# One PSUM bank for the cross attention's maxima, and the second group behind the values

### What does this kernel compute?

```python
def _attention(x, cond, wq, wk, wv, wo, bo):
    q = (x @ wq).reshape(B, Sq, N_HEADS, D_HEAD)
    k = (cond @ wk).reshape(B, Sk, N_HEADS, D_HEAD)
    v = (cond @ wv).reshape(B, Sk, N_HEADS, D_HEAD)
    attn = jnp.einsum('bqhd,bkhd->bhqk', q, k) * D_HEAD ** (-0.5)
    attn = jax.nn.softmax(attn, axis=-1)
    out = jnp.einsum('bhqk,bkhd->bqhd', attn, v).reshape(B, Sq, N_HEADS * D_HEAD)
    return out @ wo + bo

h = _layernorm(x, g1, b1)
x = _attention(h, h, wq1, wk1, wv1, wo1, bo1) + x
h = _layernorm(x, g2, b2)
x = _attention(h, cond, wq2, wk2, wv2, wo2, bo2) + x
h = _layernorm(x, g3, b3)
a, gate = jnp.split(h @ w_ff1 + b_ff1, 2, axis=-1)
return a * gelu(gate) @ w_ff2 + b_ff2 + x
```

### What does the change do?

The cross attention's `mx_banks` has one bank, the one the self attention uses. The groups of a tile become separate steps, and in a tile with two the second one's matmul is issued behind the tile's value matmuls; VectorE's order stays as it was. Group n now waits until group n - 1 has been reduced. The second bank is used for nothing else there. The first pair's groups, made at the end of the self attention by `maxima(CROSS, ...)`, use the one bank too, and there several groups follow each other directly.

```diff
-        mx_banks = {SELF: mx_ps[0:1], CROSS: mx_ps}
+        mx_banks = {SELF: mx_ps[0:1], CROSS: mx_ps[0:1]}
...
                 if not catching:
                     for k in range(n0, n1):
-                        steps[k].append(("mx", (nxt, share(k - n0, n1 - n0))))
+                        for n in share(k - n0, n1 - n0):
+                            steps[k].append(("mx", (nxt, range(n, n + 1))))
...
-                        after = []
+                        after, asked = [], False
                         for what, arg in steps[t]:
...
-                            if what == "mx":
+                            if what == "mx" and st is CROSS and asked:
+                                after.append((what, arg))
+                            elif what == "mx":
                                 maxima(st, *arg)
+                                asked = True
...
                         values(pr, t)
                         for what, arg in after:
+                            if what == "mx":
+                                maxima(st, *arg)
+                                continue
                             if what != "out":
                                 prep_free(nxt.g + 1)
```

### What did one profiled run look like?

How to read it: one execution, slowest core, us unless ns; L and a number is a source line. 1 busy time by engine, 2 the same in 40 slices (tenths; PEclk the granted TensorE clock), 3 DMA queues, 4 the chain that set the end, 5 groups by cost and what they waited for, 6 DMA issues and landing times.

```text
span 1892.5 us, 32407 instructions
## 1 busy us (share of the span) xinstructions
PE 1860.3 (98%) x9436; PEld 1515.1 (80%) x9436; DVE 1473.6 (78%) x2902; ACT 1324.5 (70%) x2784; POOL 287.3 (15%) x327
## 2 busy tenths in 40 slices
PE   7999999999999999999999999999999999999998
PEld 6888888778778777777777788777787877778777
DVE  5777777778878787878787878787878787877765
ACT  3788888666676667666667666766776676767773
POOL 1433333210100010001000100010001000101011
PEclk9999999999999999999999999999999999999999
DMA  4000000010000000000000000000000000000000
GB/s 124 1 2 1 0 0 1 1 30 1 1 14 1 1 1 14 1 1 1 15 1 1 1 14 1 1 1 15 1 1 1 14 1 1 1 1 1 1 1 23
DMA packets 97006, 14.17 MB, mean 7 GB/s; under 512 B 88976, under 2 KB 96016, under 8 KB 96848
## 3 DMA queue, kind: packets, MB, share of 16 engines
q1 hardware_dynamic: 94240, 11.90, 4.3%
q10 hardware_dynamic: 2608, 0.34, 0.2%
HBM read 10.89 MB, written 1.05 MB: 6 GB/s over the span
## 4 chain that ended last, share of the span: by engine, by line
PE 94%; DVE 3%; issue 2%; DMA 1%; ACT 0%; SPq 0%; POOL 0%; DVEq 0%; ACTq 0%
PE bank L1316 12%; PE bank L1317 11%; PE bank L1333 11%; PE bank L1318 11%; PE bank L1336 11%; PE bank L1334 11%; PE bank L1289 10%; PE bank L1249 6%; PE bank L1104 2%; PE bank L1105 2%; PE bank L1106 2%; PE bank L1285 2%; DVE p_lo L956 1%; DVE mxp L937 1%; PE bank L1480 1%
## 5 line engine op out<-in xcount | busy, mean ns | idle before, releaser
L679 ACT ACTIVATE p<-bank 128x512 f32<-128x512 f32 (+1 forms) x960 | 581.4, 606 | 273.2 <-PE bank L1318 273.0
L937 DVE TENSOR_REDUCE mxp<-bank 128x1 f32<-128x400 f32 (+1 forms) x1024 | 562.1, 571 | 192.7 <-PE bank L1289 175.0
L956 DVE TENSOR_TENSOR p_lo<-p,p_hi 128x512 fp32r<-128x512 f32 (+1 forms) x960 | 692.3, 721 | 20.2 <-ACT p_hi L680 12.8
L680 ACT ACTIVATE p_hi<-bank 128x512 fp32r<-128x512 f32 (+1 forms) x960 | 580.9, 605 | 0.0
L1316 PE MATMUL bank<-q_hi,ct_hi 97*128 97x512 f32 (+1 forms) x832 | 332.1, 399 | 6.1 <-ACT p_hi L680 4.7
L1333 PE MATMUL bank<-p_hi,cn_hi 128*97 128x512 f32 (+1 forms) x832 | 337.8, 406 | 0.0
L1317 PE MATMUL bank<-q_lo,ct_hi 96*128 96x512 f32 (+1 forms) x832 | 331.0, 398 | 0.0
L1318 PE MATMUL bank<-q_hi,ct_lo 96*128 96x512 f32 (+1 forms) x832 | 328.8, 395 | 0.0
L1336 PE MATMUL bank<-p_lo,cn_hi 128*97 128x512 f32 (+1 forms) x832 | 327.8, 394 | 0.4 <-DVE p_lo L956 0.4
L1334 PE MATMUL bank<-p_hi,cn_lo 128*97 128x512 f32 (+1 forms) x832 | 327.4, 393 | 0.0
L1289 PE MATMUL bank<-ct_hi,q_hi 96*128 96x400 f32 (+1 forms) x1024 | 311.3, 346 | 7.3 <-DVE mxp L937 7.0
(11 more groups left out here) (114 smaller groups left out, 1932.9 us busy)
## 6 DMA issues: line engine op xcount, KB each, us to landing
q_hi<-negm SPq DMA_DIRECT2D x512, 0.5 KB, 2.0
craw<-in_ctx SPq DMA_DIRECT2D x8, 576.0 KB
raw<-in_L_xattn_wq SPq DMA_DIRECT2D x2, 512.0 KB, 4.5
wo<-in_L_xattn_wo SPq DMA_DIRECT2D x2, 512.0 KB, 8.7
out<-xs SPq DMA_DIRECT2D x4, 256.0 KB, 2.3
xs<-in_x SPq DMA_DIRECT2D x1, 896.0 KB, 14.8
raw<-in_L_xattn_wk SPq DMA_DIRECT2D x1, 512.0 KB, 6.6
raw<-in_L_xattn_wv SPq DMA_DIRECT2D x1, 512.0 KB, 7.9
```

Source lines behind the costliest of these rows:

```text
L679: nc.scalar.activation(p_32[0:kr, k, :], s_ps[bank][0:kr, :], ACT.Exp, scale=SCALE)
L680: nc.scalar.activation(p_hi[0:kr, k, :], s_ps[bank][0:kr, :], ACT.Exp, scale=SCALE).then_inc(s["exp_done"], 1)
L937: v.tensor_reduce(mxp[:, k, n // 4, n % 4:n % 4 + 1], mx[n % len(mx)][:, 0:MXW[n % 4]], AX.X, ALU.max).then_inc(s["mx_read"], 1)
L956: v.tensor_tensor(out=p_lo[0:kr, k, :], in0=p_32[0:kr, k, :], in1=p_hi[0:kr, k, :].bitcast(F32), op=ALU.subtract).then_inc(s["plo_done"], 1)
```

### What were the times without the change?

| | before |
|---|---|
| time, median of 3 runs | 1899.62 us (1899.14 to 1899.81) |
| time of the profiled execution | 1894.28 us |
| its span | 1892.5 us |
| TensorE (PE) busy | 1860.3 us, 98% |
| VectorE (DVE) busy | 1473.6 us, 78% |
| ScalarE (ACT) busy | 1324.5 us, 70% |
| chain of waits that ended last | PE 94%, DVE 3%, issue 2%, DMA 1% |
| PE busy from 480 to 1840 us | 1349.65 of 1360.00 us |
| DVE busy from 480 to 1840 us | 1087.15 of 1360.00 us |
| granted TensorE clock, whole span | 1.00 |

### What was expected?

The prediction took TensorE to bound the cross attention; 92 us for usual pairs, 15 for catch-up pairs and about 6 for the self attention's end made 113 us over 1,899 us: 2,012 us, range 1,970 to 2,045, chance 0.95 slower.

### What happened to the run time?

The edit cost 6.9% of the run time.

| | before | after |
|---|---|---|
| time, median | 1899.58 us (1899.14 to 1899.81) | 2030.59 us (2028.59 to 2031.58) |
| ratio | | 1.0689, 95% interval 1.0670 to 1.0707 |
| profiled execution: time, span | 1894.28, 1892.5 us | 2030.07, 2028.2 us |
| granted TensorE clock, mean | 1.00 | 0.994 |
| a usual pair of the cross attention | 22.77 us | 24.40 us |

The kernel is 6.9% slower. A "usual pair" is the distance between the last value matmuls of consecutive head pairs, median of the 57 pairs that are neither catch-up nor the last two. The values of both pages are from one profiled execution each. The one of the kernel before ran at a granted clock of 1.00 throughout and is 5 us faster than that kernel's median: of 20 later executions of that kernel, the five at 1.00 took 1,893.1 to 1,895.5 us, the twelve at 0.996 or 0.997 took 1,897.9 to 1,901.3 us.

What follows compares the result with a forecast made beforehand.

Steps and rivals of the forecast that it cites:

- catch-up: Five cross attention pairs with 33 tiles of two max groups: 66 holes of 0.23 us, 15 us forecast.
- TensorE sets the end in the cross attention, and a hole goes straight through: Cross attention: TensorE busy 1,349.65 of 1,360 us, so any hole the change opens there lengthens the kernel.
- seven holes of 0.23 us: Usual cross attention pair: 4 held second groups and 3 held next-tile first groups, 1.6 us; times 57 pairs, 92 us.
- The length given for the cross attention: The cross attention was put at about 1,450 of the kernel's 1,894 us.
- The chain: Tile with two max groups: second matmul may start 1.00 us after the first, while TensorE gets there at 0.88 us.
- Second groups of a tile and first groups of the next are held alike: Cross attention: each held group costs 0.12 us waiting plus 0.11 us exposed weight load, 0.23 us, in both places.
- The strongest way to the other side: Cross attention: reductions end just in time, weight load stays hidden, nothing is held, 1,899 us; chance 0.03 within 0.2%, 0.02 faster.
- The end of the self attention: Nine groups directly behind another there, 0.93 us each, partly waited for already: about 6 us.

### Why was the prediction right?

The main cause of the slowdown is the single bank: a max group may start only when VectorE has reduced the one before, and at seven of the 16 groups of a pair of heads that comes about 0.12 us after TensorE is ready, after which the weight load, no longer hidden, costs another 0.11 us. TensorE bounds the cross attention, so these holes add up at the end. Given its second bank back, with the new order kept, the kernel took 1,897.6 us, against 1,899.6 before and 2,030.6 with the change: nothing of the slowdown is left.

Point by point:

- **TensorE sets the end in the cross attention, and a hole goes straight through.** Right. A usual pair of heads grew from 22.77 to 24.40 us, by 1.63 us, where seven holes of 0.23 us were forecast to make 1.6. Over the 57 usual pairs that is 93 us (forecast 92). The length given for the cross attention, about 1,450 us, was rough: from the last value matmul of the self attention to its own it took 1,490 us, a figure that enters no term of the sum.
- **The chain: first matmul to start of its reduction 0.38 us, reduction 0.57 us, hand-over to the held matmul 0.05 us.** Right: in a double tile after the change the reduction started 0.38 us behind its matmul and ended 0.06 us before the held one started. With reductions that read 400, 280 and 64 columns, and so took 0.57, 0.45 and 0.22 us, the hole was 0.23, 0.11 and about 0 us. The first step takes away the waiting, 0.12 us for a reduction 0.125 us shorter; the second takes away the exposed weight load.
- **Second groups of a tile and first groups of the next are held alike.** Right; both holds stand in the timeline, 1.01 and 1.12 us behind the matmul whose reduction they wait for, where 1.00 and 1.11 were reckoned.
- **The five pairs that follow the denser list of groups ("catch-up").** 15 us forecast, 15.7 measured.
- **The strongest way to the other side, that the order behind the values hides it all.** It did not happen. The order does help, but only by half: with the single bank and the old order the kernel took 2,169.9 us, since a second group then came 1.01 us behind the first instead of 0.18, with TensorE idle in between instead of adding the values.
- **The end of the self attention.** This term was mis-sized: 6 us forecast, 10.3 measured. With two banks for those groups alone the kernel took 11.1 us less. The nine groups directly behind another make 9 x 0.93 = 8.4 us, and the prediction took about 2 off for waits that were there before. Those, of 0.90 and 0.41 us, did fall away, but elsewhere there TensorE now waited 1.33 and 1.07 us, longer than the 0.67 us that most of the other held groups waited. The sum also held only waits. In the changed kernel the granted clock also fell to half there, in two stretches of 3.4 and 6.8 us: the windows view (PE, PEld, DVE, ACT, POOL busy, then the clock) gives

```profile
core 0: us, PE busy (x) PEld busy (x) DVE busy (x) ACT busy (x) POOL busy (x), PEclk, DMA share, GB/s
352.00:353.00 1.00, 0.00 (x0) 0.00 (x0) 0.96 (x2) 0.00 (x0) 0.00 (x0) 1.00 0.08 1
353.00:356.00 3.00, 2.98 (x12) 2.70 (x13) 0.57 (x1) 0.60 (x1) 0.00 (x0) 0.58 0.01 3
356.00:360.00 4.00, 2.27 (x8) 1.15 (x7) 2.62 (x7) 1.14 (x4) 1.45 (x2) 0.89 0.00 0
360.00:366.00 6.00, 4.67 (x16) 3.65 (x15) 1.88 (x4) 0.60 (x1) 0.00 (x0) 0.53 0.04 3
```

  TensorE had waited 1.33 us for a reduction just before the first of these stretches. The eight small output matmuls at 354.44 us took 1.58 us instead of 0.80, and 512-column matmuls came every 0.43 us instead of 0.23; summed up to 363.9 us this makes about 2 of the 10.3 us, an estimate from these distances.
- **What the sum left out.** 18 us, as 131 were measured and 113 forecast; between the two profiled spans, which the following goes by, it is 23 us, since the one before had no stretch at half clock but its last 1.4 us. Beside the 4 us of the self attention, the trace shows three places. In seven pairs, those in which the next batch's context is transposed, the growth was 2.5 to 2.9 us instead of 1.63, 8 us in all. There VectorE also makes the low parts of the queries' input and of the context, and TensorE's waits for a reduction in one such pair were

```profile
921.41 0.45 PE L1290 MATMUL bank<-ct_hi,q_hi 96*128 96x400 f32 x1 [0.80 <-DVE mxp L938]
...
924.27 0.45 PE L1290 MATMUL bank<-ct_hi,q_hi 96*128 96x400 f32 x1 [0.57 <-DVE mxp L938]
...
925.94 0.45 PE L1290 MATMUL bank<-ct_hi,q_hi 96*128 96x400 f32 x1 [0.53 <-DVE mxp L938]
```

  where the kernel before has one, of 0.8 us. In the two pairs at the jumps of the hardware loop the growth was 5.1 and 4.1 us instead of 1.63, 6 us in all. The tail behind the attention took 1.5 us more; 3.4 us of it ran at half clock, also with the new order and two banks, where it is as long. With the 93, 15.7 and 10.3 us this makes about 135 of the 136 us between the two profiled spans.

The Trainium skill's page "Perfetto Trace Analysis", in "Identifying Performance Opportunities", says that a gap which repeats on the engine that should be saturated can mean too few PSUM or SBUF buffers. The trace agrees: seven holes in each usual pair, 1.63 us together, and with the second bank back none. In "Optimizing Tensor Performance" the same page wants independent matmul groups to go round different PSUM banks, so that reading one out overlaps the next group; here a second bank was worth 133 us with the groups spread (2,030.6 against 1,897.6), and 270 us (2,169.9 against 1,899.6) with them together.

The longer wait at the loop's jumps comes from the held group too. TensorE waited 2.37 and 2.32 us there before and 3.78 and 3.30 us after. The branch that closes the loop (line 254) occupies TensorE's sequencer, the part that hands the engine its instructions; the rows give its duration in ns (least, median, most) and its start. Around the first jump, before and after:

```profile
L254 PEldq COMPARE_BRANCH  x1: 3673/3673/3673, 924.5 to 924.5; - x1
925.58 0.39 PE L1336 MATMUL bank<-p_lo,cn_hi 65*97 65x512 f32 x1
928.34 0.50 PE L1316 MATMUL bank<-q_hi,ct_hi 97*128 97x512 f32 x1 [2.37 <-ACT p_hi L680]
...
986.38 0.45 PE L1290 MATMUL bank<-ct_hi,q_hi 96*128 96x400 f32 x1
L254 PEldq COMPARE_BRANCH  x1: 3952/3952/3952, 986.5 to 986.5; - x1
990.61 0.79 PE L1317 MATMUL bank<-q_hi,ct_hi 97*128 97x512 f32 x1 [3.78 <-issue]
```

| kernel | matmuls that start after the branch has begun | branch, us | TensorE's wait, us |
|---|---|---|---|
| new order, two banks | 7 and 7 | 3.48, 3.70 | 1.98, 2.19 |
| before | 6 and 6 | 3.67, 3.71 | 2.37, 2.32 |
| old order, one bank | 3 and 3 | 3.77, 3.44 | 3.02, 2.68 |
| changed, 64 columns reduced | 1 and 1 | 4.05, 3.33 | 3.78, 3.06 |
| changed | 0 and 0 | 3.95, 3.47 | 3.78, 3.30 |

The branch takes about as long in each. Before, six matmuls had been handed over ahead of it and ran under it. After the change the last instruction ahead of the branch is a max group that waits for a reduction; the branch begins 0.09 us behind that group's start, and nothing is left to run under it. This holds with the shorter reduction too, where that group is not late but passes its semaphore only just before its turn. The longer waits make 2.4 of the 6 us. The rest is about the price of the half clock, under which TensorE worked for 4.6 and 3.4 us behind the two waits, with matmuls 0.43 us apart instead of 0.23: 3.7 us, an estimate from these rows. The profiled execution before had no half clock there. What the branch does in its 3.3 to 4.1 us stays open.

### What carries over to other kernels?

With one buffer, the price of a hand-over isn't the reader's busy time but the chain write, read-out, signal, restart, set against the work that the writer can do in between. Here that work (0.88 us) fell 0.12 us short of the chain (1.00 us), and missing it by so little cost 0.23 us, as the matmul's weight load then stood in the open. Before giving a bank away, add up this chain from the rows for each place where it recurs, and where it falls short put more independent matmuls between the two groups or shorten the reduction: with one of 0.22 us instead of 0.57 the single bank cost 12.6 us instead of 131. Look also at what stands last ahead of a loop's jump: a held matmul there left nothing to run under the branch.

### What did the runs show of the hardware?

- A matmul held by a semaphore cost more than its wait. Its weight load and it start together and the next matmul comes 0.29 us later, against 0.18 us when the weights were loaded ahead: 0.11 us for a 128-column load that the page gives as 0.188 us.
- PE busy stayed at 98% in both pages while the time grew by 6.9%. A matmul's recorded end lies about 0.17 us behind the start of the next (0.40 less 0.23), and this covers most of a hole of 0.24 us. The idle time before weight loads showed them (60.9 us before the change and 245.4 after, for the max groups), the busy share did not.
- Five stretches of the changed kernel's span, 24 us in all, ran at a granted clock of one half, 1.2 instead of 2.4 GHz: two at the end of the self attention, one at each of the loop's jumps, where TensorE stood idle for 3.78 and 3.30 us, one in the feed forward, behind a wait of 2.15 us. At half clock 512-column matmuls came every 0.43 us instead of 0.23. The kernel before had none but its last 1.4 us in its profiled execution; twelve of its 20 later ones had a mean clock of 0.996 or 0.997 and took some 5 us longer than the five at 1.00. With the new order and two banks there were two in the profiled execution, one of them at a jump with a wait of 2.19 us, so the single bank is not needed for it. The Trainium skill's page "TensorE: Matmul & The Clock Gate", in "What's actually happening", says that the clock has these two levels alone; the trace agrees, as its clock record holds 0.5 and 1.0 and nothing between.
- The branch that closes the hardware loop held TensorE's sequencer for 3.3 to 4.1 us at both jumps in all seven kernels. TensorE's wait there was 2.0 and 2.2 us where seven matmuls had been handed over ahead of the branch, and 3.3 to 3.8 us where none had.
